# Message stage of a graph network: three gather buffers, edge rows stored from ScalarE's queue, another ReLU order

## The chip, the cores and the metric

The kernel runs on one core of a Trainium2 chip. The metric is the device time of one launch in microseconds, the median of several runs. A separate profiled execution gives the trace. Engines: PE (TensorE), DVE (VectorE), ACT (ScalarE), POOL (GpSimd), SP (SyncE). SP computes nothing: it issues transfers and waits. ACT and POOL have queues for transfers too, and an engine that issues or waits holds up what stands behind in its own program.

## The reference

50000 nodes with 96 features, 50000 edges sorted by destination, in float32. First a mean of normalised neighbours is added to each node (layer 0). Then layer 1:

```python
def _mlp(h, W, b, gamma, beta):
    h = relu(h @ W + b)
    mu = mean(h, axis=0); var = mean(square(h - mu), axis=0)
    return gamma * (h - mu) * rsqrt(var + EPS) + beta
node_feat = _mlp(x, W_node, ...)
edge_feat = _mlp(edge_attr, W_edge, ...)
message = _mlp(concatenate([x[row], x[col], edge_feat], axis=1), W_msg, ...)
return segment_sum(message, col) + node_feat
```

Here x is the layer's normalised input, and the result is added to the features. The message's matmul is split into three products: one of the source node (P), one of the destination node (Q), one of the edge's features (F). P and Q are made per node in an earlier stage and stand in a table in HBM.

## The kernel before

The stages run one after another: setup, plan, mean (layer 0, and the P, Q and node table), message, finish. The change touches `message_phase` alone, which runs from about 1071 to 1818 us of the trace.

It works on 79 groups (`GROUPS`) of 640 (`GE`) edges and as many nodes. For each group j of edges:

- POOL gathers the P rows of the edges' source nodes into `got`, with 5 indirect DMAs of 128 rows. `got` has 2 buffers: group j waits until the store of group j - 2 has landed (`rows_stored`).
- PE and ACT make the edge features: `edge_features` (PE), `edge_relu` (ACT, in two parts), `edge_products` (PE, ten passes into `ps_f`).
- DVE adds both in `finish_rows`, once the gathers have landed, and tells `rows_ready`.
- SP stores the 640 rows to `edge_rows2` in HBM (`store_edges`).

Then, some groups later, for each group g of nodes (8 bins of 80):

- SP loads Q and the node rows (`load_q_y`) and, with starts that it reads into registers, for each bin 128 edge rows from `edge_rows2` (`load_rows`, into `er`, a ring of R = 3). It needs the stores of the groups up to g + 1, and it waits for the last two of those semaphores, for the aggregation (`agg_mm`) and for the squares (`sq_ready`) of group g - 3.
- DVE builds one-hot matrices (`relative`, `one_hot`); PE turns them (`turn_hot`), ACT copies them (`take_hot`), PE spreads Q to the edges (`expand_q`), DVE adds (`add_q`), ACT takes the ReLU (`message`) and the square (`square`), PE sums the messages by node (`aggregate`), ACT copies the sums (`take_sums`) and stores them (`store_sums`, from `s_t` with 2 buffers). All but the loads go in two halves h = 0 and 1.

Edge groups run ahead of node groups by `LEAD2` = 5. The order of the work is written by hand in a `step` for each engine. A step holds U = 6 groups. `pipe` writes steps 0, 11, 12 and the last group out, and steps 1 to 10 are a hardware loop, 60 groups, whose register values cost instructions of their own (`sp_wait` also counts `sp_turn` there). POOL's program is written out whole. In SP's step a group is: `load_q_y` of the next group, then `load_ea` (edge attributes) and `store_edges`, then `load_rows` of the group after next. In ACT's step: `take_hot` 0, of the last group `take_sums` 1, `store_sums` and `square` 1, then `take_hot` 1, `message` 0, `edge_relu` 0, `message` 1, `edge_relu` 1, `square` 0, `take_sums` 0.

Of the kernel before, what the change touches and what calls it, by code (L numbers as in the profile page):

```python
# [10 lines left out]
P = 128  # L11
N = 50000
E = 50000
C = 96
# [1605 lines left out]
def message_phase(nc, v):  # L1620
# [18 lines left out]
    with ExitStack() as st:  # L1639
# [6 lines left out]
        def bank(name, n=1):  # L1646
            return st.enter_context(nc.psum_tensor(name + "mq", [P, n * 512], F32))

        got = sb("got", [P, 2, WP2, ROW])
        ea = sb("ea", [32 * R, GE])  # L1650
        ef = sb("ef", [P, GE])
        er = sb("er", [P, R, BW, ROW])
# [3 lines left out]
        q = sb("q", [P, 2, QW])  # L1656
        y = sb("y", [P, 2, WP2, C])
        sq, acc = sb("sq", [P, HALF, C]), sb("acc", [P, HALF, C])
        s_t = sb("s_t", [SROWS, 2, GE])
        s_sum = v.s_sum  # L1660
        ps_t, ps_q, ps_s, ps_f, ps_ef = bank("ps_t", 2), bank("ps_q", 2), bank("ps_s", 2), bank("ps_f"), bank("ps_ef")

        ea_in = [sem(f"ea_in{r}") for r in range(R)]
        rows_in = [sem(f"rows_in{r}") for r in range(R)]
        q_in, y_in, gathered, rows_stored, s_stored = ([sem(f"{n}{u}") for u in range(2)] for n in (
            "q_in", "y_in", "gathered", "rows_stored", "s_stored"))
        (ef_mm, ef_relu, f_mm, rows_ready, base_set, rel_ready, rel_low, hot_ready, t_mm, hot_t_ready, q_mm, added, msg_ready,
         agg_mm, s_ready, sq_ready, acc_done, y_scaled, y_done) = (sem(n) for n in (
             "ef_mm", "ef_relu", "f_mm", "rows_ready", "base_set", "rel_ready", "rel_low", "hot_ready", "t_mm", "hot_t_ready", "q_mm",
# [36 lines left out]
        with nc.Block() as block:  # L1706
            @block.sync
            def _(sp):
                def sp_wait(sem_, value):
                    wait(sp, sem_, value)  # L1710
                    if not isinstance(value, int):
                        sp.sem_inc(sp_turn, 1)

                def load_ea(i, u):
                    r = u % R
                    sp_wait(ef_mm, 2 * (number(i, u) - R) + 2)
                    n = E - (GROUPS - 1) * GE if is_end(i, u) else GE
                    sp.dma_start(ea[32 * r:32 * r + ED, 0:n], v.ea_t[:, bass.ds(number(i, u) * GE, n)]).then_inc(ea_in[r], 16)

                def store_edges(i, u):  # L1720
                    j = number(i, u)
                    sp_wait(rows_ready, j + 1)
                    sp.dma_start(v.edge_rows2[bass.ds(j * GE, GE), :].rearrange("(k p) c -> p k c", p=P), got[:, u % 2, :, :]
                                 ).then_inc(rows_stored[u % 2], 16)

                def load_q_y(i, u):
                    g = number(i, u)
                    sp_wait(q_mm, 2 * (g - 1))
                    sp.dma_start(q[0:BIN, u % 2, 0:BW * C].rearrange("p (w c) -> p w c", c=C), v.pqy_tab[bass.ds(g * GE, GE), C:2 * C].rearrange("(w n) c -> n w c", n=BIN)
                                 ).then_inc(q_in[u % 2], 16)  # L1730
                    sp_wait(y_done, g - 1)
                    k = NWIN - WP2 * (GROUPS - 1) if is_end(i, u) else WP2
                    sp.dma_start(y[:, u % 2, 0:k, :], v.pqy_tab[bass.ds(g * GE, k * P), 2 * C:3 * C].rearrange("(w p) c -> p w c", p=P)
                                 ).then_inc(y_in[u % 2], 16)

                def load_rows(i, u):
                    g = number(i, u)
                    r = u % R
                    _, first_rows = nc.values_load_multi_w_load_instructions(
                        v.bin_starts[0:1, bass.ds(BW * g, BW)], engines=(sp.engine,), min_val=0, max_val=E,  # L1740
                        skip_runtime_bounds_check_because="sums of counts of E edges are at most E")
                    need = at(i, u, BIN_LEAD - 1)
                    if not exists(*need):
                        need = (STEPS, 0)
                    for a in (need, at(*need, -1)):
                        sp_wait(rows_stored[a[1] % 2], 16 * (times(*a, 2) + 1))
                    sp_wait(agg_mm, 2 * (g - R) + 2)
                    sp_wait(sq_ready, 2 * (g - R) + 2)
                    for w in range(BW):
                        sp.dma_start(er[:, r, w, :], v.edge_rows2[bass.ds(first_rows[w], P), :]).then_inc(rows_in[r], 16)  # L1750

                def edge_loads(i, u):
                    if exists(*at(i, u, 2)):
                        load_ea(*at(i, u, 2))
                    if exists(*at(i, u, -1)):
                        store_edges(*at(i, u, -1))

                sp.wait_ge(prepared, 1)
                load_ea(0, 0)
                load_ea(0, 1)  # L1760
                for u in range(LEAD2):
                    edge_loads(0, u)
                    if u == LEAD2 - 2:
                        load_q_y(0, 0)
                        load_rows(0, 0)
                load_rows(0, 1)

                def step(i):
                    for u in groups(i):
                        if exists(*at(i, u, 1)):  # L1770
                            load_q_y(*at(i, u, 1))
                        if exists(*at(i, u, LEAD2 - 1)):
                            edge_loads(*at(i, u, LEAD2))
                        if exists(*at(i, u, 2)):
                            load_rows(*at(i, u, 2))
                pipe(sp, step)
                for u in range(2):
                    sp.wait_ge(rows_stored[u], 16 * ((GROUPS + 1 - u) // 2))

            @block.gpsimd  # L1780
            def _(pool):
                for j in range(GROUPS):
                    wait(pool, rows_stored[j % 2], 16 * (j // 2))
                    for k in range(WP2):
                        c = j * WP2 + k
                        pool.indirect_dma_start(got[:, j % 2, k, 0:C], None, p_rows[:, :],  # L1786
                                                bass.IndirectOffsetOnAxis(ap=v.src3[:, c:c + 1], axis=0)).then_inc(gathered[j % 2], 16)

            @block.vector
            def _(dve):  # L1790
                for w in range(BW):
                    dve.memset(base[:, w:w + 1], float(w * BIN))
                for u in range(2):
                    dve.memset(got[:, u, :, C:A1], 1.0)
                    dve.memset(q[64:P, u, :], -1e30)
                    dve.memset(hot_t[64:P, u, :], 0.0)
                    dve.memset(s_t[C:SROWS, u, :], 1.0)
                    dve.memset(q[0:64, u, BW * C:], 0.0)
                    dve.memset(hot[:, u, :], 0.0)
                dve.memset(ef[C:P, :], 1.0)  # L1800
# [6 lines left out]
                def finish_rows(i, u):  # L1807

                    j = number(i, u)
                    wait(dve, gathered[u % 2], 16 * WP2 * (times(i, u, 2) + 1))  # L1810
                    dve.tensor_copy(got[:, u % 2, :, A1], v.dst_f[:, bass.ds(j * WP2, WP2)])
                    wait(dve, f_mm, j + 1)
                    rows = got[:, u % 2, :, 0:C]
                    dve.tensor_tensor(rows, rows, ps_f[:, 0:WP2 * C].rearrange("p (k c) -> p k c", k=WP2), ALU.add).then_inc(rows_ready, 1)

                def relative(i, u):
# [161 lines left out]
            def _(act):  # L1978
                def edge_relu(i, u, part):
# [3 lines left out]
                    wait(act, f_mm, j)  # L1983
                    act.activation(ef[0:C, lo:hi], ps_ef[0:C, 0:hi - lo], ACT.Relu, bias=v.be).then_inc(ef_relu, 1)  # L1984

                def take_hot(i, u, h):
                    g = number(i, u)
                    wait(act, t_mm, 2 * g + h + 1)
# [15 lines left out]
                def take_sums(i, u, h):  # L2004
                    g = number(i, u)
                    wait(act, agg_mm, 2 * g + h + 1)
                    if h == 0:
                        wait(act, s_stored[u % 2], 16 * times(i, u, 2))
                    act.sem_inc(act_turn, 1)
                    act.activation(s_t[0:A1, u % 2, h * HALF * BIN:(h + 1) * HALF * BIN], ps_s[0:A1, h * 512:h * 512 + HALF * BIN],  # L2010
                                   ACT.Identity, accum_out=s_sum[:, bass.ds(2 * g + h, 1)]).then_inc(s_ready, 1)

                def store_sums(i, u):
                    g = number(i, u)
                    wait(act, s_ready, 2 * g + 2)
                    act.sem_inc(act_turn, 1)
                    act.dma_start(v.st_tab[bass.ds(g, 1), :, :].rearrange("a r n -> r (a n)"), s_t[:, u % 2, :]).then_inc(s_stored[u % 2], 16)

                act.wait_ge(prepared, 1)
                for u in range(LEAD2):  # L2020
                    edge_relu(0, u, 0)
                    edge_relu(0, u, 1)

                def step(i):
                    for u in groups(i):
# [3 lines left out]
                        if last:  # L2029
                            take_sums(*last, 1)  # L2030
                            store_sums(*last)
                            square(*last, 1)
                        take_hot(i, u, 1)
                        message(i, u, 0)
                        if more:
                            edge_relu(*more, 0)
                        message(i, u, 1)
                        if more:
                            edge_relu(*more, 1)
                        square(i, u, 0)  # L2040
                        take_sums(i, u, 0)
                pipe(act, step)
                take_sums(STEPS, 0, 1)
                store_sums(STEPS, 0)
                square(STEPS, 0, 1)
                for u in range(2):
                    act.wait_ge(s_stored[u], 16 * ((GROUPS + 1 - u) // 2))


def finish_phase(nc, v):  # L2050
# [198 lines left out]
```

## Time and profile before

| What | us |
|---|---|
| Median of 3 runs (1932.36 to 1946.16) | 1942.5 |
| Profiled execution | 1956.76 |
| Its span, first to last instruction | 1955.1 |
| PE busy (77% of the span) | 1513.1 |
| DVE busy (59%) | 1160.4 |
| ACT busy (48%) | 933.6 |
| POOL busy (43%) | 831.8 |

Busy times are unions of the instructions of an engine; PE's are modelled at their ends and hold some waiting. Transfers are listed by queue: `SPq`, `ACTq` and so on mark what an engine's sequencer issues, and such instructions do not count as busy. "Idle before" an instruction is the time in which its engine did nothing, with what ended it. The DMA share is the mean busy share of the core's 16 DMA engines; packets overlap, so that it is no exact measure of how full they are. The granted TensorE clock is given as a share of full speed.

### The profile page before, as it was taken

To read this page: it belongs to the slowest core of one execution; us is meant where nothing else is said; L and a number is where in the kernel's file an instruction comes from. 1 tells how busy PE (TensorE), PEld (TensorE's weight loads), DVE (VectorE), ACT (ScalarE), POOL (GpSimd) and SP (SyncE) were. 2 spreads that over 40 slices of the span, in tenths; PEclk is the share of its full clock that TensorE was granted. 3 is DMA by queue.
4 is the path that set the end of the run, shared out by engine and by line. 5 is a ranking of instruction groups with operands and counts; after the bars stand their busy time and mean duration, and the time that the engine had idled before them with its cause. 6 is when DMAs were issued, how large, how long until landed. Compare 5 with 4: busy or idle time off the path is not lost. (4 is left out here: it accounts for less than half of the span.)

```text
span 1955.1 us, 41580 instructions
## 1 busy us (share of the span) xinstructions
PE 1513.1 (77%) x8932; PEld 1139.0 (58%) x8932; DVE 1160.4 (59%) x4078; ACT 933.6 (48%) x2267; POOL 831.8 (43%) x849
## 2 busy tenths in 40 slices
PE   6888324088888888888886798888888898898793
PEld 2222012076676776776775476666666676677793
DVE  5777595167756767777753265555555555566451
ACT  6999600045535555555542255555555554555000
POOL 1000100746646666666620565555555555552000
PEclk9999975589969999999975699999999999998897
DMA  4555490368767888888872598988888888898899
GB/s 138 184 181 175 148 27 1 91 187 235 223 185 230 234 229 241 236 231 235 233 172 65 111 200 185 192 179 186 185 180 185 190 183 182 190 209 169 243 354 273
DMA packets 544815, 365.31 MB, mean 187 GB/s; under 512 B 404767, under 2 KB 505891, under 8 KB 544712
## 3 DMA queue, kind: packets, MB, share of 16 engines
q1 hardware_dynamic: 454502, 263.30, 54.3%
q0 software_dynamic: 28592, 58.30, 12.8%
q10 hardware_dynamic: 61618, 42.71, 7.7%
q14 instruction: 85, 0.70, 0.1%
q8 instruction: 18, 0.29, 0.1%
HBM read 203.90 MB, written 160.21 MB: 186 GB/s over the span
## 5 line engine op out<-in xcount | busy, mean ns | idle before, releaser
L1421 POOL DMA_INDIRECT gotmp<-h_tab,idxmp x400 | 411.7, 1029 | 344.9 <-DMA edge_rows<-gotmp 130.3
L1786 POOL DMA_INDIRECT gotmq<-pqy_tab,shared x395 | 394.7, 999 | 382.7 <-DMA edge_rows<-gotmq 212.1
L1552 PE MATMUL ps_omp<-w_cat,htmp 97*128 97x288 f32 x784 | 236.1, 448 | 70.3 <-ACT htmp L1605 69.6
L1533 PE MATMUL ps_aggmp<-ermp,hotmp 96*128 96x97 f32 x1568 | 204.9, 288 | 67.5 <-DVE hotmp L1460 67.5
L1533 PEld LDWEIGHTS ps_aggmp<-ermp,hotmp 96*128 96x128 f32 x1568 | 207.4, 206 | 79.3 <-issue 67.8
L1552 PEld LDWEIGHTS ps_omp<-w_cat,htmp 97*128 97x128 f32 x784 | 151.8, 204 | 133.2 <-ACT htmp L1605 52.0
L376 PE MATMUL ps_e<-x,w_e 4*96 4x500 f32 x200 | 177.2, 1056 | 38.5 <-DMA x<-in_ea_t 38.2
L1935 PEld LDWEIGHTS ps_qmq<-qmq,hot_tmq 128*128 128x128 f32 x1264 | 160.6, 199 | 66.9 <-ACT hot_tmq L1990 59.1
L1935 PE MATMUL ps_qmq<-qmq,hot_tmq 128*128 128x128 f32 x1264 | 189.2, 295 | 10.1 <-ACT hot_tmq L1990 7.3
L1916 PE MATMUL ps_fmq<-w_ef,efmq 128*128 128x128 f32 x790 | 135.0, 310 | 62.0 <-ACT efmq L1984 61.7
L1611 ACT ACTIVATE mommp<-mommp,eps 128x4 f32<-128x4 f32 x98 | 29.1, 297 | 321.3 <-DVE mommp L1494 317.4
L1996 ACT ACTIVATE ermq<-ermq 128x384 f32<-128x384 f32 x158 | 82.6, 523 | 204.4 <-DVE ermq L1844 203.9
L1916 PEld LDWEIGHTS ps_fmq<-w_ef,efmq 128*128 128x128 f32 x790 | 107.6, 205 | 103.5 <-ACT efmq L1984 72.4
L1945 PE MATMUL ps_smq<-hotmq,ermq 128*97 128x97 f32 x1264 | 146.6, 262 | 21.7 <-ACT ermq L1996 21.2
L1851 DVE TENSOR_TENSOR accmq<-accmq,sqmq 128x384 f32<-128x384 f32 x158 | 88.2, 558 | 111.2 <-ACT sqmq L2002 111.0
L1588 ACT ACTIVATE xnmp<-x,minemp 128x96 f32 (+1 forms) x392 | 150.2, 461 | 0.5 <-DVE minemp L1502 0.5
L1945 PEld LDWEIGHTS ps_smq<-hotmq,ermq 128*97 128x97 f32 x1264 | 132.3, 175 | 29.9 <-ACT ermq L1996 29.4
L399 ACT ACTIVATE x<-x,mom 128x96 f32<-128x96 f32 x391 | 144.0, 456 | 2.2 <-DVE mom L329 2.0
L376 PEld LDWEIGHTS ps_e<-x,w_e 4*96 4x96 f32 x200 | 47.6, 263 | 166.6 <-issue 108.1
L1907 PE MATMUL ps_efmq<-eamq,w_e 32*96 32x384 f32 (+1 forms) x316 | 129.0, 489 | 14.5 <-DMA eamq<-in_ea_t 11.1
L1460 DVE TENSOR_TENSOR hotmp<-relmp,line 96x1024 f32<-96x1024 f32 x98 | 119.4, 1218 | 0.0
L1990 ACT ACTIVATE hot_tmq<-ps_tmq 81x512 f32<-81x512 f32 x158 | 92.7, 586 | 50.6 <-PE ps_tmq L1924 49.0
(192 smaller groups left out, 2367.6 us busy)
## 6 DMA issues: line engine op xcount, KB each, us to landing
pqy_tab<-pqymp SPq DMA_DIRECT2D x98, 576.0 KB
ermq<-edge_rows SPq DMA_DIRECT2D x632, 49.0 KB
ermp<-edge_rows SPq DMA_DIRECT2D x392, 73.5 KB
st_tab<-s_tmq ACTq DMA_DIRECT2D x79, 280.0 KB
s_tfin<-st_tab SPq DMA_DIRECT2D x79, 280.0 KB, 5.5
edge_rows<-gotmp SPq DMA_DIRECT2D x100, 196.0 KB
edge_rows<-gotmq SPq DMA_DIRECT2D x79, 245.0 KB, 5.2
qmq<-pqy_tab SPq DMA_DIRECT2D x79, 240.0 KB
```

The costliest lines, as they stand in the source:

```text
L376: pe.matmul(ps_e[j % BANKS][0:C, 0:CHUNK], v.w_e[0:ED, :], attr[:, u, j - sum(SHARE[:u]), :], start=True, stop=True).then_inc(e_mm, 1)
L399: op = act.activation(xout[0:rows, u, r * C:(r + 1) * C], xin[0:rows, u, r * C:(r + 1) * C], ACT.Relu, scale=mom[0:rows, u, 6, r:r + 1], b ...
L1421: pool.indirect_dma_start(got[:, u, k, 0:C], None, v.h1_tab[:, :], bass.IndirectOffsetOnAxis(ap=idx[:, u, 0, k:k + 1], axis=0)).then_inc(g ...
L1460: dve.tensor_tensor(hot[:, u, :, :], rel[:, u, :].unsqueeze(2).to_broadcast([WP_E, RS, P]), v.line[0:WP_E, :].unsqueeze(1).to_broadcast([W ...
L1533: m = pe.matmul(ps_agg[:, u * 512 + w * A1:u * 512 + (w + 1) * A1], hot[:, u, w * SLOTS + r, :], er[:, u, w, r * ROW:r * ROW + A1], start= ...
L1552: m = pe.matmul(ps_o[:, w * 512:w * 512 + 3 * C], ht[:, u, w * P:(w + 1) * P], v.w_cat[:, :], start=True, stop=True)
L1588: op = act.activation(xn[:, u, w, :], v.x1[:, bass.ds(g * W * C + w * C, C)], ACT.Identity, scale=mine[:, u, w:w + 1], bias=mine[:, u, W + ...
L1786: pool.indirect_dma_start(got[:, j % 2, k, 0:C], None, p_rows[:, :], bass.IndirectOffsetOnAxis(ap=v.src3[:, c:c + 1], axis=0)).then_inc(ga ...
L1907: pe.matmul(ps_ef[0:C, 0:hi - lo], v.w_e[32 * r:32 * r + 32, :], ea[32 * r:32 * r + 32, lo:hi], start=True, stop=True).then_inc(ef_mm, 1)
L1916: m = pe.matmul(ps_f[:, k * C:k * C + WIDE], ef[:, k * P:(k + 1) * P], v.w_ef[:, :], start=True, stop=True)
L1935: m = pe.matmul(ps_q[:, h * 512 + w * C:h * 512 + w * C + WIDE], hot_t[:, h, w * P:(w + 1) * P], q[:, u % 2, c:c + WIDE], start=True, stop ...
L1945: m = pe.matmul(ps_s[0:A1, h * 512 + w * BIN:h * 512 + w * BIN + NODES], er[:, u % R, h * HALF + w, 0:A1], hot[:, u % 2, c:c + NODES], sta ...
```

## The change

`got` gets three buffers (R) instead of two, and its semaphores go by three. `s_t` has one buffer instead of two: the first half's copy of a group waits until the sums of the group before have landed. `store_edges` moves from SP to ACT: in the step it stands behind `square` 1 of the last group and ahead of `take_hot` 1, and it works on the group that DVE has just finished (g + 4). In the part ahead of the step it stands behind the ReLUs of the next group. `load_rows` waits for three store semaphores instead of two. In ACT's step the second `edge_relu` part stands ahead of the second `message` part. The wait for the last stores is ACT's instead of SP's.

```diff
-        got = sb("got", [P, 2, WP2, ROW])
+        got = sb("got", [P, R, WP2, ROW])
...
-        s_t = sb("s_t", [SROWS, 2, GE])
+        s_t = sb("s_t", [SROWS, GE])
...
-                def store_edges(i, u):
-                    j = number(i, u)
-                    sp_wait(rows_ready, j + 1)
-                    sp.dma_start(v.edge_rows2[bass.ds(j * GE, GE), :].rearrange("(k p) c -> p k c", p=P), got[:, u % 2, :, :]
-                                 ).then_inc(rows_stored[u % 2], 16)
...
-                    for a in (need, at(*need, -1)):
-                        sp_wait(rows_stored[a[1] % 2], 16 * (times(*a, 2) + 1))
+                    for a in (at(*need, -d) for d in range(R)):
+                        if exists(*a):
+                            sp_wait(rows_stored[a[1] % R], 16 * (times(*a, R) + 1))
...
-                    if exists(*at(i, u, -1)):
-                        store_edges(*at(i, u, -1))
...
-                    wait(pool, rows_stored[j % 2], 16 * (j // 2))
+                    wait(pool, rows_stored[j % R], 16 * (j // R))
...
+                def store_edges(i, u):
+                    j = number(i, u)
+                    wait(act, rows_ready, j + 1)
+                    act.sem_inc(act_turn, 1)
+                    act.dma_start(v.edge_rows2[bass.ds(j * GE, GE), :].rearrange("(k p) c -> p k c", p=P), got[:, u % R, :, :]
+                                  ).then_inc(rows_stored[u % R], 16)
...
                     if h == 0:
-                        wait(act, s_stored[u % 2], 16 * times(i, u, 2))
+                        wait(act, s_stored, 16 * g)
...
                 for u in range(LEAD2):
                     edge_relu(0, u, 0)
                     edge_relu(0, u, 1)
+                    if u:
+                        store_edges(0, u - 1)
...
                             square(*last, 1)
+                        if exists(*at(i, u, LEAD2 - 1)):
+                            store_edges(*at(i, u, LEAD2 - 1))
                         take_hot(i, u, 1)
                         message(i, u, 0)
                         if more:
                             edge_relu(*more, 0)
-                        message(i, u, 1)
                         if more:
                             edge_relu(*more, 1)
+                        message(i, u, 1)
```

## Rows read from the trace of the kernel before

**Rows 1.** Busy time by stretch: us, engines with busy us and instructions, clock, DMA share, GB/s.
```profile
core 0: us, PE busy (x) PEld busy (x) DVE busy (x) ACT busy (x) POOL busy (x), PEclk, DMA share, GB/s
1450.00:1550.00 100.00, 85.05 (x587) 67.63 (x587) 56.96 (x146) 52.78 (x132) 56.53 (x57) 0.97 0.87 187
1550.00:1650.00 100.00, 85.79 (x578) 68.80 (x578) 54.41 (x137) 51.74 (x129) 51.84 (x53) 0.93 0.86 182
1650.00:1750.00 100.00, 89.69 (x619) 71.26 (x618) 59.40 (x153) 55.60 (x138) 59.20 (x59) 0.97 0.90 195
```

**Rows 2.** Waits, 1150 to 1700 us: who, for what, us in total, times, longest.
```profile
POOL gotmq L1786 <- DMA edge_rows<-gotmq: 173.5, 60, 5.5
ACT ermq L1996 <- DVE ermq L1844: 161.8, 99, 5.6
DVE gotmq L1811 <- DMA gotmq<-pqy_tab,shared: 102.7, 60, 3.4
...
PE ps_fmq L1916 <- ACT efmq L1984: 58.7, 48, 4.2
DVE relmq L1826 <- DMA ermq<-edge_rows: 44.7, 28, 4.1
```

**Rows 3.** Waits of SP's queue, 1150 to 1700 us, all of them.
```profile
SPq L1712 <- DVE gotmq L1814: 0.4, 1, 0.4
SPq L1729 <- PE ps_qmq L1935: 0.2, 1, 0.2
```

**Rows 4.** Timeline of SP's queue: start us, us, engine, line, operation.
```profile
1302.93 0.36 SPq L1718 DMA_DIRECT2D eamq<-in_ea_t  x1
...
1311.63 0.36 SPq L1718 DMA_DIRECT2D eamq<-in_ea_t  x1
1312.24 0.41 SPq L1723 DMA_DIRECT2D edge_rows<-gotmq  x1
1314.31 3.98 SPq L1750 DMA_DIRECT2D ermq<-edge_rows  x8
1318.55 0.33 SPq L1729 DMA_DIRECT2D qmq<-pqy_tab  x1
...
1319.98 0.66 SPq L1718 DMA_DIRECT2D eamq<-in_ea_t  x1
...
1323.05 3.95 SPq L1750 DMA_DIRECT2D ermq<-edge_rows  x8
1330.80 0.33 SPq L1729 DMA_DIRECT2D qmq<-pqy_tab  x1
```

**Rows 5.** Lines 1729 and 1739 by themselves: ns min/median/max, first and last start.
```profile
L1729 SPq FUSED_REGOPS  x60: 51/58/91, 1162.6 to 1704.4; - x60
...
L1739 SPq TENSOR_LOAD <-bin_starts x79: 525/929/1835, 1101.5 to 1796.1; - x79
```

**Rows 6.** The tiles got and s_t by themselves: ns min/median/max; landing in us.
```profile
L1786 POOL DMA_INDIRECT gotmq<-pqy_tab,shared x395: 938/944/1429, 1071.8 to 1774.2; - x198
L1794 DVE MEMSET gotmq<- x2: 62/62/62, 1071.4 to 1074.5; 128x5 f32 x2
...
DMA to landing us min/median/max: 3.3/5.2/7.4
...
L1797 DVE MEMSET s_tmq<- x2: 592/592/592, 1073.1 to 1076.2; 16x640 f32 x2
```

**Rows 7.** Timeline of ACT and DVE through one group.
```profile
1306.92 0.42 ACT L2010 ACTIVATE s_tmq<-ps_smq 97x320 f32<-97x320 f32 x1
...
1309.29 0.66 DVE L1814 TENSOR_TENSOR gotmq<-gotmq,ps_fmq 128x480 f32<-128x480 f32 x1
1309.47 0.36 ACTq L2017 DMA_DIRECT2D st_tab<-s_tmq  x1
1309.94 0.53 ACT L2002 ACTIVATE sqmq<-ermq 128x384 f32<-128x384 f32 x1 [0.69 <-ACT s_tmq L2010]
1310.37 0.57 ACT L1990 ACTIVATE hot_tmq<-ps_tmq 81x512 f32<-81x512 f32 x1
...
1314.37 0.52 ACT L1996 ACTIVATE ermq<-ermq 128x384 f32<-128x384 f32 x1 [2.37 <-DVE ermq L1844]
...
1315.56 0.42 ACT L2010 ACTIVATE s_tmq<-ps_smq 97x320 f32<-97x320 f32 x1
```

**Rows 8.** SP's queue in the unrolled part, and its longest wait, 1708 to 1805 us.
```profile
1714.66 0.40 SPq L1723 DMA_DIRECT2D edge_rows<-gotmq  x1
...
1729.13 0.42 SPq L1729 DMA_DIRECT2D qmq<-pqy_tab  x1
...
1736.45 0.42 SPq L1729 DMA_DIRECT2D qmq<-pqy_tab  x1
...
1762.66 0.51 SPq L1723 DMA_DIRECT2D edge_rows<-gotmq  x1
...
SPq L1723 <- DVE gotmq L1814: 5.0, 3, 3.3
```

**Rows 9.** Waits, 1072 to 1160 us, the start of the stage.
```profile
DVE gotmq L1811 <- DMA gotmq<-pqy_tab,shared: 25.2, 8, 7.6
POOL gotmq L1786 <- DMA edge_rows<-gotmq: 20.5, 9, 7.6
```

More of the change, by code:

```diff
@@ L1664, in message_phase @@
         rows_in = [sem(f"rows_in{r}") for r in range(R)]
-        q_in, y_in, gathered, rows_stored, s_stored = ([sem(f"{n}{u}") for u in range(2)] for n in (
-            "q_in", "y_in", "gathered", "rows_stored", "s_stored"))
+        gathered, rows_stored = ([sem(f"{n}{r}") for r in range(R)] for n in ("gathered", "rows_stored"))
+        q_in, y_in = ([sem(f"{n}{u}") for u in range(2)] for n in ("q_in", "y_in"))
+        s_stored = sem("s_stored")
         (ef_mm, ef_relu, f_mm, rows_ready, base_set, rel_ready, rel_low, hot_ready, t_mm, hot_t_ready, q_mm, added, msg_ready,
@@ L1776, in _ @@
                 pipe(sp, step)
-                for u in range(2):
-                    sp.wait_ge(rows_stored[u], 16 * ((GROUPS + 1 - u) // 2))
             @block.gpsimd
@@ L1782, in _ @@
                 for j in range(GROUPS):
-                    wait(pool, rows_stored[j % 2], 16 * (j // 2))
+                    wait(pool, rows_stored[j % R], 16 * (j // R))
                     for k in range(WP2):
                         c = j * WP2 + k
-                        pool.indirect_dma_start(got[:, j % 2, k, 0:C], None, p_rows[:, :],
-                                                bass.IndirectOffsetOnAxis(ap=v.src3[:, c:c + 1], axis=0)).then_inc(gathered[j % 2], 16)
+                        pool.indirect_dma_start(got[:, j % R, k, 0:C], None, p_rows[:, :],
+                                                bass.IndirectOffsetOnAxis(ap=v.src3[:, c:c + 1], axis=0)).then_inc(gathered[j % R], 16)
             @block.vector
@@ L1792, in _ @@
                     dve.memset(base[:, w:w + 1], float(w * BIN))
+                for r in range(R):
+                    dve.memset(got[:, r, :, C:A1], 1.0)
+                dve.memset(s_t[C:SROWS, :], 1.0)
                 for u in range(2):
-                    dve.memset(got[:, u, :, C:A1], 1.0)
                     dve.memset(q[64:P, u, :], -1e30)
                     dve.memset(hot_t[64:P, u, :], 0.0)
-                    dve.memset(s_t[C:SROWS, u, :], 1.0)
                     dve.memset(q[0:64, u, BW * C:], 0.0)
@@ L1809, in finish_rows @@
                     j = number(i, u)
-                    wait(dve, gathered[u % 2], 16 * WP2 * (times(i, u, 2) + 1))
-                    dve.tensor_copy(got[:, u % 2, :, A1], v.dst_f[:, bass.ds(j * WP2, WP2)])
+                    wait(dve, gathered[u % R], 16 * WP2 * (times(i, u, R) + 1))
+                    dve.tensor_copy(got[:, u % R, :, A1], v.dst_f[:, bass.ds(j * WP2, WP2)])
                     wait(dve, f_mm, j + 1)
-                    rows = got[:, u % 2, :, 0:C]
+                    rows = got[:, u % R, :, 0:C]
                     dve.tensor_tensor(rows, rows, ps_f[:, 0:WP2 * C].rearrange("p (k c) -> p k c", k=WP2), ALU.add).then_inc(rows_ready, 1)
@@ L2007, in take_sums @@
                     if h == 0:
-                        wait(act, s_stored[u % 2], 16 * times(i, u, 2))
+                        wait(act, s_stored, 16 * g)
                     act.sem_inc(act_turn, 1)
-                    act.activation(s_t[0:A1, u % 2, h * HALF * BIN:(h + 1) * HALF * BIN], ps_s[0:A1, h * 512:h * 512 + HALF * BIN],
+                    act.activation(s_t[0:A1, h * HALF * BIN:(h + 1) * HALF * BIN], ps_s[0:A1, h * 512:h * 512 + HALF * BIN],
                                    ACT.Identity, accum_out=s_sum[:, bass.ds(2 * g + h, 1)]).then_inc(s_ready, 1)
@@ L2016, in store_sums @@
                     act.sem_inc(act_turn, 1)
-                    act.dma_start(v.st_tab[bass.ds(g, 1), :, :].rearrange("a r n -> r (a n)"), s_t[:, u % 2, :]).then_inc(s_stored[u % 2], 16)
+                    act.dma_start(v.st_tab[bass.ds(g, 1), :, :].rearrange("a r n -> r (a n)"), s_t[:, :]).then_inc(s_stored, 16)
                 act.wait_ge(prepared, 1)
@@ L2045, in _ @@
                 square(STEPS, 0, 1)
-                for u in range(2):
-                    act.wait_ge(s_stored[u], 16 * ((GROUPS + 1 - u) // 2))
+                act.wait_ge(s_stored, 16 * GROUPS)
+                for r in range(R):
+                    act.wait_ge(rows_stored[r], 16 * ((GROUPS + R - 1 - r) // R))
 def finish_phase(nc, v):
```

## The prediction, made before the result was known

> **What bounds the kernel now.** I read the stage table first, then the waits of the stretch in which the message loop runs, then the queue of SyncE (SP) by itself, because no engine in the table is full. In the stage table TensorE (PE) is busy 85 to 90 us of 100, DVE 54 to 59, ACT 52 to 56, POOL 52 to 59, and the DMA engines stand at 0.86 to 0.90 [rows 1]. The list of waits [rows 2] shows that everybody waits for transfers or for one another: POOL 173.5 us for the store that frees its gather buffer, DVE 102.7 us for gathers and 44.7 us for the sorted rows, ACT 161.8 us for DVE. The one that never waits is SP's queue: in 550 us it waits 0.6 us in all [rows 3]. So the bound is the queue that issues. The timeline shows how it is filled [rows 4]: eight loads of sorted rows take 3.98 us, then q, y, edge attributes and the edge store, then a load of eight registers (median 0.93 us [rows 5]), without a free place; the edge-attribute loads start 8.70 and 8.35 us apart. Once in six groups there is a hole: the last row load ends at 1327.00 and the next q load starts at 1330.80, 3.80 us, where the same step took 0.26 us at 1318.29. This is the loop's branch. Sixty groups are issued between 1162.6 and 1704.4 us [rows 5], 541.8 / 59 = 9.18 us a group, or 55.1 us for six. The other engines follow SP.
>
> The gather ring is the second cycle, and it is close. DVE finished its rows at 1309.95, SP stored them only at 1312.24 [rows 7, 4]: 2.3 us in which the rows were ready and SP was not. A store lands 5.2 us after issue (3.3 to 7.4), and one gather instruction takes 0.94 us [rows 6]; five with gaps of 0.3 are 6.1 us. From 1714.7 on the loop is unrolled and SP is cheaper; there the stores go out at 1714.66 and 1762.66, six groups of 8.00 us, and SP waits 5.0 us for DVE [rows 8]. With two buffers 8.0 us a group is thus what the ring allows when SP has room.
>
> **The change, part by part.**
> 1. The edge store leaves SP. From the end of the edge-attribute issue (1311.99) to the end of the store (1312.65) SP spends 0.66 us a group, its wait, register work and issue [rows 4].
> 2. The row loads wait for three buffers' stores instead of two. From 1312.65 to 1314.31 SP spends 1.66 us, of which the register load is 0.93 [rows 4, 5]; the rest, 0.73 us, is four waits with their registers, 0.18 each at most, and nothing at least if a wait shares an instruction. I take 0.15. The stores themselves are not late: they go out in ACT's place one iteration ahead. Net for SP: 0.66 - 0.15 = 0.51 us a group; ends 0.48 and 0.66. The hole of the loop stays as it is.
> 3. Loop: 60 groups x 0.51 = 31 us. Because SP never waits there, this comes off the path whole, until another engine is full.
> 4. Third gather buffer. POOL's 173.5 us of waiting goes, and with it DVE's 102.7. In the loop I cost this at nothing: SP is the bound, and the cover is its queue. It matters where SP is not full, at both ends. At the start DVE waits 25.2 us for gathers in eight times and POOL 20.5 us for stores [rows 9], but the products of the first five groups come from PE alone, ACT in turn with it; only the wait from the third group on can go. In ACT's place a store of the start stands behind the next group's ReLUs, which can take the gain back. One memset of 0.59 us ahead of it all goes, for one of 0.06 [rows 6]. I take 5 us together (0 to 12). At the end 12 groups run at 8.00 us; SP's own work there is the 7.32 us from 1729.13 to 1736.45 less the store's 0.4 [rows 8], but PE was busy 0.897 of the time [rows 1]. I take 0.3 us a group, 4 us (0 to 10).
> 5. ACT gets the store: a wait, registers, an issue of 0.41 us (SP's own row; ACT's for its other store is 0.36 [rows 4, 7]), behind the second half's square and ahead of the second hot_t copy. The square (0.53 us) covers most; the copy followed at 0.43 us, so it starts 0.2 to 0.7 us later, I take 0.4. It stands in a chain: hot_t, PE, DVE, message. Queued behind the waiting store are the hot_t copy and all later work of ACT; its rows were ready at 1309.95 and ACT would ask at about 1310 [rows 7], so the wait is nothing or a few tenths. As SP is the bound, 0.4 us in a chain that has slack costs nothing; if the slack is gone it is 60 x 0.4 = 24 us (rival 1).
> 6. ReLU order. ACT idled 2.37 us for DVE ahead of the second message part, and the second edge ReLU stood behind it; PE waited 58.7 us for that ReLU in 48 places [rows 7, 2]. In the new order this goes, about 1 us in those groups. Where DVE is early, the message is held instead for at most PE's edge product (some 1 us). Net gain of the compute chain 0 to 1 us a group, which pays for part 5; nothing of the total while SP is the bound.
> 7. One buffer for the sums, and the wait for the edge stores at the end moved from SP to ACT (nothing: they landed groups before). The first half's sums must wait until the last store has landed. From issue (1309.47) to that copy (1315.56) is 6.09 us [rows 7]. The landing of this store has no row; the nearest is the edge store's, 3.3 to 7.4 us, median 5.2 [rows 6]. At 5.2 it costs nothing, at 7.4 it costs 1.3 us. I take nothing.
>
> Sum: 31 + 5 + 4 = 40 us, less 5 for groups in which compute and not SP is late now that the two are close (an estimate, a tenth of a microsecond over some 50 groups): 35 us. The profiled execution took 1956.8 us for a span of 1955.1 and becomes 1922; the median of the runs is 14 us lower, 1942.5, and becomes 1907.5. I forecast 1907.
>
> SP's queue does nothing but issue, so a page and a row can be weighed here. The Trainium skill (DMA: Bandwidth & Descriptors, "Issuing engines are not separate DMA queues") says that DMAs started from several engines run on the same 16 DMA engines, and that spreading them saves sequencer time only, usually small beside the transfer. By that rule the change would be worth nothing wherever transfers are the bound. The row says that here the sequencer's time is the bound (rival 3 is the case where it isn't).
>
> **Rivals.**
> Rival 1, compute takes over (0.20). ACT's 0.4 us lands on the chain and the chain already takes the 8.0 us of the unrolled part: 8.4 x 6 = 50.4, and part of SP's 3.8 us hole stays uncovered, some 2.5: 53 us against 55.1. Ten passes save 20 us or less, the ends nothing: 1925 to 1935. For it: PE's 85 to 90 us of 100. Against: PE's "busy" holds waits for ReLU, and DVE waits for gathers in every group.
> Rival 2, slower (0.07). The sums' store lands late, because the edge store now follows it in ACT's queue and shares the DMA engines with the row loads. The cycle is landing + the 2.55 us from the first half's copy (1306.92) to the next issue (1309.47) [rows 7]. It decides from a mean landing of 9.2 - 2.55 = 6.6 us; at 7.4, the edge store's longest, a group takes 9.95 us, 0.77 x 79 = 61 us more: 2003; at 7.0, 1972. Against: the median of 5.2.
> Rival 3, the DMA engines are the bound (0.08). The share is 0.87 at 9.18 us a group, so it would reach 1 at 8.0; I need 8.6, 0.93. If small packets queue before that, row loads land later as SP issues earlier, and nothing comes: 1935 to 1945. Against: the shares of the stage stood at 0.90 where groups ran at 8.0 to 8.4 us.
> Rival 4, the loop's hole goes too (0.10). SP's loop gets shorter by the store's instructions. If that is enough to end the 3.5 us hole (3.80 less the usual 0.26), ten passes save up to 35 us more; I count 27 of it, since SP at 9.18 - 0.51 - 0.58 = 8.1 us a group stands level with the 8.0 of the unrolled part: 1880. For it: no other queue shows such a hole. Against: three or so instructions of about fifty a group go.
> The Trainium skill (Runtime: NRT & Kernel Launch, "Instruction fetch mechanics") has a taken branch stall when its target lies outside the window of two pages held; by it the hole stays while the body is long, and ACT's grown body might earn one. The trace agrees in that the longest loop, SP's, is the one with the hole.
>
> **How the numbers follow.** The forecast's own case (0.55) is a gain of 25 to 50 us, 1892 to 1918. The range takes in rival 1 and most of rival 4: 1880 to 1936; outside are rival 2, half of rival 3 and some of rival 4. One per cent, 19 us, is about what a measurement can tell from nothing: faster needs less than 1923. Faster: 0.55 + 0.10 + 0.09 of rival 1 = 0.74. Same: the rest of rival 1 and rival 3, 0.19. Slower: 0.07.
>
> **What would show it.** SP's timeline: q load to q load 7.9 us inside a pass, still a hole of 3 us once in six. POOL's wait for stores gone. PE's wait for the edge ReLU near nothing. Stores out of ACT's queue. No wait of ACT's sums copy for a landing. It is wrong if SP starts to wait for PE or ACT in many groups, or if ACT's wait ahead of the hot_t copy grows.

## The result

The kernel takes 1856.8 us (median of 3 runs, 1855.04 to 1859.34) against 1942.5; the ratio is 0.958 with an interval of 0.953 to 0.962. The forecast was 1907 with a range of 1880 to 1936: the sign is right, the size is not, and the time lies outside the range. A second measurement of each unchanged kernel, beside the kernel before on the same chip, gave 0.959 (0.952 to 0.965) for the kernel after and 1.002 (0.997 to 1.007) for the kernel before against itself. Some executions of a kernel are slower than its others whatever the code; the times here and below are medians of all, the ratios leave the slow ones out.

The loop of the message stage can be read in two rows. SP's loop ends with a branch, ten times; from the first to the last are nine passes of six groups. Columns: line, engine, operation, count, ns min/median/max, first and last start in us. Of the kernel before, with the first instruction of the loop and the sums' stores:

```profile
L1691 SPq FUSED_REGOPS  x10: 50/50/56, 1162.4 to 1660.8; - x10
L1691 SPq COMPARE_BRANCH  x10: 48/50/53, 1216.4 to 1712.9; - x10
...
L2017 ACTq DMA_DIRECT2D st_tab<-s_tmq x79: 322/323/410, 1121.4 to 1814.9; - x79
```

Of the kernel after, with the first instruction of the loop, the q loads, the sums' stores and the first memset of the stage:

```profile
L1692 SPq FUSED_REGOPS  x10: 50/50/56, 1128.2 to 1565.8; - x10
L1692 SPq COMPARE_BRANCH  x10: 40/45/50, 1179.6 to 1613.3; - x10
...
L1724 SPq FUSED_REGOPS  x60: 60/65/80, 1128.4 to 1605.6; - x60
...
L2018 ACTq DMA_DIRECT2D st_tab<-s_tmq x79: 322/341/389, 1090.1 to 1712.1; - x79
...
L1787 DVE MEMSET gotmq<- x3: 62/62/62, 1042.0 to 1042.1; 128x5 f32 x3
```

A pass falls from (1712.9 - 1216.4) / 9 = 55.17 us to (1613.3 - 1179.6) / 9 = 48.19 us; a group takes (1605.6 - 1128.4) / 59 = 8.09 us, 9.18 before [rows 5]. From the stage's first memset to the last branch are 571.3 us where 641.5 were [rows 6 has the first memset], 70 us less, and the part behind it, to the last store of the sums, is 98.8 us instead of 102.0. So the change is worth some 73 us in its stage. The rest of the distance between the two profiles lies ahead of the stage, in code that is the same: the first memset stands at 1042.0 us instead of 1071.4. That is not the change. In the two kernels measured again it stands at 1060.3 (before) and 1059.7 (after), with spans of 1947.3 and 1869.4, 78 us apart, on two chips. The granted clock ahead of the stage goes with it. The same 3530 matmuls, from 343 us to the stage's first memset, in columns as in [rows 1], of the profile of before and then of after:

```profile
343.00:1071.00 728.00, 567.89 (x3530) 475.54 (x3530) 447.60 (x2088) 341.87 (x785) 411.66 (x400) 0.88 0.71 203
```

```profile
343.00:1042.00 699.00, 535.64 (x3530) 448.25 (x3530) 447.39 (x2096) 341.56 (x785) 412.84 (x400) 0.94 0.74 211
```

In the kernels measured again the mean over the same work is 0.91 (before) and 0.90 (after). Over all 17 profiles the memset comes, within a few us, later the longer the clock stood at half ahead of it, from 1042.0 us with 128 us of half clock (counted from 300 us on) to 1073.5 with 206. Longer stretches at half clock came in kernels with either code, so below I compare passes first and whole times second.

SP's queue around the branch, of the kernel after (compare [rows 4]):

```profile
1318.56 1.17 SPq L1719 DMA_DIRECT2D eamq<-in_ea_t  x1
1321.10 3.97 SPq L1746 DMA_DIRECT2D ermq<-edge_rows  x8
1325.80 0.34 SPq L1724 DMA_DIRECT2D qmq<-pqy_tab  x1
```

The row loads end at 1325.07 and the next q load starts at 1325.80, 0.73 us, where 3.80 us stood before. The hole at the branch is gone. I had said that it stays. The hole comes only where the branch is taken: behind the tenth and last branch of the kernel before the next instruction starts after 0.05 us, behind the other nine after 2.5 to 3.4 us.

A stretch and the waits of the kernel after; the waits are those of 1150 to 1600 us (450 us; compare [rows 1, 2]):

```profile
1450.00:1550.00 100.00, 90.81 (x669) 72.51 (x668) 64.05 (x161) 59.13 (x150) 63.49 (x63) 1.00 0.89 208
```

```profile
POOL gotmq L1779 <- DMA edge_rows<-gotmq: 96.4, 54, 4.9
ACT efmq L1978 <- PE ps_efmq L1901: 90.8, 55, 1.7
...
DVE relmq L1820 <- DMA ermq<-edge_rows: 63.2, 36, 4.0
...
PE ps_qmq L1929 <- ACT hot_tmq L1991: 26.9, 66, 0.5
ACT ermq L1997 <- DVE ermq L1838: 21.7, 17, 2.9
```

PE's wait for the edge ReLU and DVE's for gathers have left the list. POOL still waits for stores: with three buffers it runs ahead until the ring is full. SP's queue has no wait at all in these 450 us. The share of the DMA engines is 0.89 where 0.87 stood.

### The profile page after: what moved, and what is told of

It is laid out like the page before. It is cut to its first block and busy times, and to the rows that moved or that the text cites. A ratio compares the mean times of both kernels' runs of the same rounds, so it can differ in the third digit from the quotient of the medians.

```text
span 1853.5 us, 41718 instructions
## 1 busy us (share of the span) xinstructions
PE 1446.5 (78%) x8932; PEld 1083.6 (58%) x8932; DVE 1161.7 (63%) x4078; ACT 930.5 (50%) x2267; POOL 843.2 (45%) x849
## 5 line engine op out<-in xcount | busy, mean ns | idle before, releaser
L1779 POOL DMA_INDIRECT gotmq<-pqy_tab,shared x395 | 404.9, 1025 | 274.8 <-DMA edge_rows<-gotmq 121.0
L1552 PE MATMUL ps_omp<-w_cat,htmp 97*128 97x288 f32 x784 | 223.6, 430 | 70.3 <-ACT htmp L1605 70.3
L1533 PE MATMUL ps_aggmp<-ermp,hotmp 96*128 96x97 f32 x1568 | 193.5, 278 | 67.2 <-DVE hotmp L1460 67.2
L1533 PEld LDWEIGHTS ps_aggmp<-ermp,hotmp 96*128 96x128 f32 x1568 | 195.9, 196 | 78.1 <-issue 67.4
L1978 ACT ACTIVATE efmq<-ps_efmq,cols 96x384 f32<-96x384 f32 (+1 forms) x158 | 81.8, 518 | 157.7 <-PE ps_efmq L1901 157.7
L1939 PE MATMUL ps_smq<-hotmq,ermq 128*97 128x97 f32 x1264 | 136.0, 250 | 7.5 <-ACT ermq L1997 6.5
L1939 PEld LDWEIGHTS ps_smq<-hotmq,ermq 128*97 128x97 f32 x1264 | 123.9, 165 | 13.4 <-ACT ermq L1997 11.6
L1910 PEld LDWEIGHTS ps_fmq<-w_ef,efmq 128*128 128x128 f32 x790 | 99.2, 200 | 30.0 <-issue 30.0
L297 POOL DMA_DIRECT2D h_tab<-x x39 | 21.1, 541 | 206.1 <-ACT x L399 206.1
L1910 PE MATMUL ps_fmq<-w_ef,efmq 128*128 128x128 f32 x790 | 114.8, 295 | 0.0
```

The source lines that it names most:

```text
L1533: m = pe.matmul(ps_agg[:, u * 512 + w * A1:u * 512 + (w + 1) * A1], hot[:, u, w * SLOTS + r, :], er[:, u, w, r * ROW:r * ROW + A1], start= ...
L1552: m = pe.matmul(ps_o[:, w * 512:w * 512 + 3 * C], ht[:, u, w * P:(w + 1) * P], v.w_cat[:, :], start=True, stop=True)
L1779: pool.indirect_dma_start(got[:, j % R, k, 0:C], None, p_rows[:, :], bass.IndirectOffsetOnAxis(ap=v.src3[:, c:c + 1], axis=0)).then_inc(ga ...
L1910: m = pe.matmul(ps_f[:, k * C:k * C + WIDE], ef[:, k * P:(k + 1) * P], v.w_ef[:, :], start=True, stop=True)
L1939: m = pe.matmul(ps_s[0:A1, h * 512 + w * BIN:h * 512 + w * BIN + NODES], er[:, u % R, h * HALF + w, 0:A1], hot[:, u % 2, c:c + NODES], sta ...
```

## The experiments

Theory A: SP's queue is the bound; the gain is the store's time in it and the hole at the branch, which hangs on the length of SP's loop. Rivals: B, the compute chain (the ReLU order); C, the ring of gather buffers. The table has all runs. "Body" is the number of SP's instructions that the trace records from one branch to the next, the pass is taken from the branch rows as above, the ratio is to the kernel before on the same chip.

| Kernel | Body | Pass, us | Time, us | Ratio |
|---|---|---|---|---|
| before | 300 | 55.17 | 1942.5 | 1 |
| before, measured again | 300 | 55.53 | 1944.6 | 1.002 (0.997 to 1.007) |
| before, 128 instructions ahead of the loop | 300 | 55.68 | 1950.4 | 1.005 (1.001 to 1.010) |
| before + ReLU order | 300 | 55.51 | 1950.7 | 1.005 (1.001 to 1.008) |
| before + store on ACT | 274 | 47.51 | 1868.7 | 0.962 (0.957 to 0.967) |
| before + attribute loads on ACT | 276 | 48.53 | 1892.0 | 0.973 (0.964 to 0.983) |
| after | 279 | 48.19 | 1856.8 | 0.958 (0.953 to 0.962) |
| after, measured again | 279 | 48.19 | 1866.0 | 0.959 (0.952 to 0.965) |
| after, store back on SP | 305 | 55.88 | 1941.1 | 0.999 (0.994 to 1.003) |
| after, old ReLU order | 279 | 48.26 | 1864.5 | 0.957 (0.949 to 0.965) |
| after, 128 instructions ahead | 279 | 47.03 | 1860.1 | 0.959 (0.953 to 0.964) |
| after + 3 in the body | 282 | 48.03 | 1855.8, 1892.1 | none |
| after + 6, ahead of the row loads | 285 | 52.13 | 1901.8 | 0.982 (0.971 to 0.993) |
| after + 6, ahead of the q load | 285 | 52.40 | 1906.1 | 0.984 (0.977 to 0.991) |
| after + 12 | 291 | 52.31 | 1906.7 | 0.982 (0.975 to 0.990) |
| after + 24 | 303 | 52.36 | 1908.5 | 0.985 (0.977 to 0.993) |
| after + attribute loads on ACT | 251 | 46.26 | 1844.1 | 0.948 (0.942 to 0.953) |

**The parts one at a time.** The order alone:

```diff
-                        message(i, u, 1)
                         if more:
                             edge_relu(*more, 1)
+                        message(i, u, 1)
```

> The kernel before with the new ReLU order of ACT alone. Theory A (SP's queue is the bound, and the gain is its 0.5 us a group and the loop's hole): SP's loop is untouched, so its passes stay at 55.1 us with the hole of 3.8 us, and the time stays at 1942 us within 5; PE's wait for the edge ReLU goes. Theory B (the compute chain of PE, ACT and DVE was a bound too, and the order freed it): passes of 52 us or less, 1915 us or less.

```profile
L1691 SPq COMPARE_BRANCH  x10: 48/50/53, 1203.3 to 1702.9; - x10
```

```profile
ACT efmq L1984 <- PE ps_efmq L1907: 83.9, 60, 2.3
...
PE ps_smq L1945 <- ACT ermq L1996: 40.9, 51, 1.7
```

The pass stays, 55.51 us. PE no longer waits for the ReLU, but ACT now waits 83.9 us for PE, and PE waits 40.9 us for the message part that the ReLU holds up (12.2 us in the kernel before). The wait changed its place. Theory B falls: the order alone brings nothing.

The move alone, with two gather buffers, two sums buffers and the old order (the store as in the change's diff, with `u % 2`):

> The kernel before with the edge store moved to ACT's queue alone: two gather buffers, two sums buffers, the old order. Theory A (SP's queue is the bound): SP's loop loses the store, a pass falls by at least 3.1 us, and the hole goes if it hangs on the length of SP's loop: 48 to 49.5 us a pass, 1865 to 1885 us. Theory C (the ring of two gather buffers takes over at once, since the unrolled part ran at 8.0 us a group and POOL waited in every group): 50 us a pass or more, 1890 us or more.

```profile
L1691 SPq COMPARE_BRANCH  x10: 40/45/45, 1205.5 to 1633.1; - x10
```

47.51 us a pass: the whole gain of the loop is here, and C falls too. The two gather buffers don't take over. The start is longer: from the first memset (1059.0) to the first branch (1205.5) are 146.5 us, 137.6 in the kernel after. Not all of that need be the buffers', since with three of them and the old order (below) it is 141.3 us; which part costs what there isn't shown.

The kernel after with the store back in SP's queue, and all the rest kept:

```diff
+                    if exists(*at(i, u, -1)):
+                        store_edges(*at(i, u, -1))
```

> The kernel after with the edge store back in SP's queue, where it stood before; three gather buffers, one sums buffer and the new order are kept. Theory A: SP's queue is as full as before, plus one wait a group: passes of 55 us or a little more, the hole is back, 1935 to 1950 us. Theory C (the third buffer brought the gain): passes near 48.5 us, under 1880 us.

```profile
L1692 SPq COMPARE_BRANCH  x10: 48/50/53, 1201.1 to 1704.0; - x10
```

55.88 us: three buffers and the new order give nothing in the loop while SP issues the store. The old order in the kernel after:

> The kernel after with the old ReLU order of ACT. Theory A: SP is still the bound at 8.0 us a group and the order is worth 0.2 us a group at most: 1857 to 1870 us. Theory B (after the change the compute chain is level with SP, and PE is busy 93 us of 100): PE's wait for the edge ReLU, 1 us in most groups, comes on top: 1890 us or more.

48.26 us a pass in the mean (single ones 46.7 to 50.1), ratio 0.957: the order is worth nothing that can be measured here, with the store on SP or on ACT.

**The hole: length or place.** Extra instructions are increments of a semaphore that nobody waits for.

```diff
                 def load_q_y(i, u):
                     g = number(i, u)
+                    if not isinstance(i, int):
+                        for _ in range(4):
+                            sp.sem_inc(sp_turn, 1)
```

> The kernel after with four semaphore increments more a group in SP's loop (nothing waits for them): its body grows from 279 to 303 recorded instructions, above the 300 of the kernel before. If SP is still the bound, 24 instructions of 0.06 to 0.07 us add 1.5 us a pass, 15 us in all. Theory L (the hole at the loop's branch hangs on the body's length): a hole of some 3 us comes back on top, together 4 to 5 us a pass, 1895 to 1905 us. Theory P (it hangs on where the body lies, or on something else the change did): 1872 us or less. If SP is not the bound any more: 1857 us.

And 128 of them ahead of the loop, in either kernel:

> The kernel after with 128 semaphore increments of SP ahead of its loop: the loop body keeps its length and lies 128 instructions further on. They take some 8 us of SP once, at a place where SP has slack or not: up to 8 us. Theory L (length decides): no hole, 1857 to 1866 us. Theory P (place decides): a hole of 2.5 to 3.4 us may come in each of ten passes, 1885 us or more.

> The kernel before with 128 semaphore increments of SP ahead of its loop: 300 instructions in the body as before, 128 further on. Theory L (length decides): the hole of 2.5 to 3.4 us stays in every pass, 1940 to 1952 us. Theory P (place decides): the hole may go, 1910 to 1920 us.

At 303 the hole is back, and 128 instructions ahead neither bring it (at 279) nor take it (at 300). They do something that none of the theories had: with 279 and 128 ahead a pass is 47.03 us, where both profiles of the kernel after have 48.19. SP waits 6.7 us there for ACT's squares in 18 places, and the median of its register load is 0.70 us instead of 0.93. It is one profile, and the cause is open, so 1 us a pass can come and go with the body unchanged. Then with two and one instead of four a group:

> The kernel after with two semaphore increments more a group in SP's loop: 291 recorded instructions in the body, between the 279 without the hole and the 300 with it. The increments cost 12 x 0.065 = 0.8 us a pass if SP is the bound, 8 us in all. Theory L (length decides) with the limit above 291: 1865 us, no hole. With the limit below 291: a hole of 2.5 to 3.6 us a pass and about 0.9 us more behind it, 1900 us.

> The kernel after with one semaphore increment more a group in SP's loop: 285 recorded instructions. 0.4 us a pass if SP is the bound. Theory L: 1861 us without the hole, 1895 us with it; together with the kernel of 291 it brackets the limit.

Both have it. The increments stood at the body's start, so that their place was still open; the next two have them ahead of the row loads, in all six groups or in three.

```diff
                     sp_wait(sq_ready, 2 * (g - R) + 2)
+                    if not isinstance(i, int):
+                        sp.sem_inc(sp_turn, 1)
```

> The kernel after with one semaphore increment more a group in SP's loop, just ahead of the row loads and not at the body's start: 285 recorded instructions. Theory L (the number decides): the hole is there as with 285 before, passes of 52.3 us, 1895 to 1910 us. Theory Q (the increments at the body's start made it): no hole, passes of 48.5 us, 1861 us.

> The same in the first three groups of the body only: 282 recorded instructions. Theory L: either passes of 48.3 us or of 52.3 us, with nothing between; it halves the bracket. A hole that grows with the number of instructions would give some 50 us.

With 285, SP's queue from the last row loads of a pass, and its branches:

```profile
1253.29 4.02 SPq L1748 DMA_DIRECT2D ermq<-edge_rows  x8
1262.29 0.34 SPq L1724 DMA_DIRECT2D qmq<-pqy_tab  x1
```

```profile
L1692 SPq COMPARE_BRANCH  x10: 45/49/53, 1205.7 to 1674.9; - x10
```

With 282:

```profile
1231.82 0.88 SPq L1748 DMA_DIRECT2D ermq<-edge_rows  x2
1233.44 0.34 SPq L1724 DMA_DIRECT2D qmq<-pqy_tab  x1
```

```profile
L1692 SPq COMPARE_BRANCH  x10: 40/45/50, 1184.9 to 1617.2; - x10
```

The distance from the last row load to the next q load is 1262.29 - 1257.31 = 4.98 us with 285 instructions and 1233.44 - 1232.70 = 0.74 us with 282, and a pass is 52.13 against 48.03 us. Three instructions cost 4.1 us a pass. It is a step, not a slope: 285, 291 and 303 all take 52.1 to 52.4 us.

One rival is left, TensorE's clock, which goes with the hole: from the first branch to the last its mean is 0.93 to 0.97 in all nine profiles with the hole and 0.99 to 1.00 in the eight without. With 285 and with 282, then one pass of the kernel with 285:

```profile
1205.70:1674.90 469.20, 416.33 (x2919) 333.36 (x2918) 280.66 (x704) 260.76 (x650) 274.58 (x272) 0.96 0.84 195
```

```profile
1184.90:1617.20 432.30, 397.54 (x2916) 317.13 (x2915) 279.33 (x703) 259.08 (x648) 278.78 (x270) 1.00 0.89 211
```

```profile
1416.04:1467.77 51.73, 44.47 (x325) 35.31 (x324) 30.80 (x78) 28.80 (x72) 30.40 (x30) 1.00 0.83 197
```

The pass at full clock throughout still takes 51.73 us, and the one just ahead of it, at 0.90, takes 53.24; in the kernel before with the new order a pass at full clock takes 55.88. So the passes are long with the hole also where the clock does not dip, and the clock is not what makes the step.

The Trainium skill (Runtime: NRT & Kernel Launch, "Instruction fetch mechanics") says that a taken branch whose target is outside the pages held makes the engine wait for a fetch. SP's runs agree with that in kind, since only its long bodies have the hole, and only behind a taken branch; which page is held when isn't shown by any of them. Nor does the step hold for every engine: TensorE's loop, matmuls and weight loads together, has 727 recorded instructions (of which the last row shows 649), and the next one starts before the branch (0.2 us) has ended.

**Another transfer.** If the length of SP's body and the time that SP needs for it are what matters, moving another transfer does it too. In the kernel before, the store stays with SP, and ACT issues the attribute loads behind the second edge ReLU, where their buffer is free without a wait:

```diff
                         if more:
                             edge_relu(*more, 1)
+                            if exists(*at(i, u, LEAD2 + R)):
+                                load_ea(*at(i, u, LEAD2 + R))
```

> The kernel before with the edge attributes' loads, not the edge store, moved from SP's loop to ACT: the body falls from 300 to some 270 recorded instructions, the store stays in SP's queue, with two gather buffers and the old order. Theory L with SP's queue as the bound: no hole (3.9 us a pass) and 0.6 us a group less (3.6 us): 47.5 to 48.5 us a pass, 1865 to 1880 us. Theory C (the store's own move matters, since it frees the gather ring): 51 us a pass or more, 1900 us or more.

```profile
L1691 SPq COMPARE_BRANCH  x10: 40/45/50, 1215.0 to 1651.8; - x10
```

```profile
SPq L1712 <- DVE gotmq L1815: 14.3, 24, 1.3
```

48.53 us a pass, as A said; the whole time, 1892, is above what I expected, with the first memset of the stage at 1073.5. Here SP does wait for DVE's rows, 14.3 us in 450, and DVE 84.7 us for gathers: with SP shorter the ring of two comes close, and a third buffer might start to have a use; no run has it with this edit and the store on SP. The same edit in the kernel after:

> The kernel after with the loads of the edge attributes moved from SP's loop to ACT's queue too, behind the second edge ReLU, where their buffer is free without a wait. SP loses 0.6 us a group more, ACT gains an issue of 0.3 to 0.4 us. Theory A (SP is still the bound at 8.0 us a group): 3 us a pass less, 1825 to 1835 us. Theory D (after the change PE, ACT and DVE are level with SP, since in two kernels without the hole SP waited 1 us a pass at 46.7 to 47.2 us): 46.5 us a pass at best, 1840 to 1850 us, and SP's queue begins to wait. Theory E (ACT's issue falls into the chain of the compute engines): slower than 1857 us.

```profile
L1692 SPq COMPARE_BRANCH  x10: 40/45/50, 1190.7 to 1607.0; - x10
```

```profile
SPq L1713 <- ACT sqmq L2008: 39.8, 45, 1.3
```

```profile
1450.00:1550.00 100.00, 93.94 (x696) 75.60 (x697) 66.53 (x168) 62.91 (x156) 66.93 (x65) 1.00 0.98 216
```

SP has some 3.6 us less to do in a pass (an estimate, 0.6 us a group), and the pass falls by 1.9. SP now waits for ACT's squares, in 45 places: the compute engines are level with it (D). The DMA engines are at 0.98 too, so that which of the two sets the pace here isn't separated. At 1844.1 us this is the fastest kernel of the study; its ratio to the kernel before is 0.948 (0.942 to 0.953).

**The kernels themselves again,** for the stage ahead:

> The kernel before, unchanged: for its own spread and for the mean stage, which the change does not touch and which took 721.7 us in the profile of before and 691.5 in that of after, with the granted clock at 0.72 and 1.00 between 540 and 600 us. Theory S (the clock's dips there fall by chance): the stage's time differs from one execution to the next, and the total lies anywhere from 1930 to 1957 us. Theory K (something of the kernel's code decides it): 721 us again, as in every profile of kernels with the code of before.

> The kernel after, unchanged: for its spread, and for the mean stage, which took 691.5 to 694.3 us in three kernels and 708 to 722 us in seven. Theory S (the clock's dips in that stage fall by chance): the stage takes 708 us or more in some profiles of this kernel too, and its runs spread over 15 us or more. Theory K (the code decides): 691 to 694 us again and a narrow spread.

This bears out theory S: the first memset of the message stage stands at 1071.4 and 1060.3 us in two profiles of the kernel before and at 1042.0 and 1059.7 in two of the kernel after, and the runs of the latter spread from 1854.3 to 1888.0 us.

## Why the prediction was wrong

**The bound** was right. SP's queue never waited in the loop of the kernel before (0.6 us in 550) or of the kernel after, and only kernels that take a transfer out of it are clearly faster. In three kernels of 47.0 to 48.3 us a pass it does wait, 4.5 to 6.7 us in 450, so that after the change the compute engines are close behind it.

**Part 1, 2, 3** (0.51 us a group, 31 us) is about right. The kernel before and the kernel after with 285 both have the hole: 55.17 - 52.13 = 3.04 us a pass, 0.51 us a group, with six increments against it (0.57 with the 55.53 us of the kernel before measured again). The store by itself, with three waits for stores on both sides, is 55.88 - 52.13 = 3.75 us a pass, 0.63 a group, where I read 0.66.

**The step that failed** is the sentence that the hole of the loop stays as it is. I had it as rival 4 with a chance of 0.10, and gave against it that three or so instructions of about fifty go. Of 300 recorded instructions 21 went, and the step lies between 282 and 285. The hole is worth 52.13 - 48.03 = 4.1 us a pass, 37 us in the nine passes that another follows: more than the whole term that I had for the store. I sized it at 3.5 us from one place and counted ten; the instructions just behind the branch are slower as well. The two add up: 10 x 3.04 + 9 x 4.1 = 67 us. From the loop's first instruction to its last branch 550.5 us became 485.1, 65 less.

I also misread the trace behind rival 4, where I called SP's loop, the one with the hole, the longest: TensorE's has 727 recorded instructions to SP's 300, and no hole.

**The handover** of 5 us did not come in the loop, and I had capped rival 4 by the 8.0 us a group of the unrolled part, the ring's floor. With three buffers that floor was not there, and even with two a pass took 47.51 us, 7.9 a group. Compute takes a share only when SP loses a second transfer: 1.9 us a pass instead of 3.6.

**Part 4.** The start gave 4.8 us (from the first memset to the loop's first instruction, 91.0 and 86.2 us) where I said 5, the end 3.2 where I said 4. That the third buffer gave them, as I argued, isn't shown: with the new order alone, and two buffers, the start is 88.4 us, with the move alone 96.5, and with three buffers, the new order and the store on SP 87.7. DVE's wait for gathers is gone. POOL's wait is not, against what I wrote: 96.4 us in 450. SP doesn't wait for it.

**Part 5** was right in size for the copy. ACT's timeline of the kernel after (compare [rows 7]):

```profile
1308.48 0.34 ACTq L2018 DMA_DIRECT2D st_tab<-s_tmq  x1
1308.93 0.52 ACT L2003 ACTIVATE sqmq<-ermq 128x384 f32<-128x384 f32 x1 [0.67 <-ACT s_tmq L2011]
1309.23 0.38 ACTq L1984 DMA_DIRECT2D edge_rows<-gotmq  x1
1309.78 0.59 ACT L1991 ACTIVATE hot_tmq<-ps_tmq 81x512 f32<-81x512 f32 x1 [0.33 <-issue]
...
1314.75 0.42 ACT L2011 ACTIVATE s_tmq<-ps_smq 97x320 f32<-97x320 f32 x1
```

The store is issued while the square runs; the copy follows 0.85 us after the square's start instead of 0.43, the 0.4 us that I took. PE waits 26.9 us for these copies in 450 us, where it waited 2.0 in 550. That this is off the path while SP is full is argued; no run takes it out by itself.

**Part 6** misjudged the order as a gain of 0 to 1 us a group for the compute chain. It trades PE's wait for the ReLU against PE's wait for the message.

**Part 7** was right: the sums' copy comes 6.27 us after the last store's issue and does not wait (rival 2 falls). **Rival 3** falls as well for this change, since the share of the DMA engines is 0.89 at 8.1 us a group, where I had scaled it to reach 1 at 8.0. **Rival 1** may describe what comes next, at 46.3 us a pass, not at 53. The profiles put the change at 73 to 78 us; the medians are 86 apart. The distance is of the size by which the stage ahead differs between executions (1042.0 to 1071.4 us in four profiles), but the runs without a profile don't show where they lost their time.

## What to carry to other kernels

Read the queue of the engine that only issues as one reads any engine: when it never waits it is the first suspect for the bound, whatever the busy table says, and here each of two transfers moved to another queue was worth its issue time, or about half of it once compute was near. Look at its loop's branch too: the hole there, where the other loops had none, came and went with three instructions, all at once. Before an experiment's whole time is believed, compare the stages that were not touched.

## What the runs showed of the hardware

SP's taken loop branch is followed by the next instruction after 0.2 us with up to 282 recorded instructions in the body, and after 2.4 to 4.4 us from 285 on (4.1 us a pass between the two), in both places where extra ones were put; 128 instructions ahead of the loop changed neither the case of 279 nor that of 300. The loops of ACT (184 to 238), DVE (157) and PE (727) never had a hole. So PE's doesn't share SP's limit, and those of ACT and DVE never came up to it.

SP's load of eight registers is elastic. Its median is 0.93 us in both kernels and 0.53 in the one with SP's queue relieved:

```profile
L1734 SPq TENSOR_LOAD <-bin_starts x79: 521/527/2556, 1082.1 to 1684.3; - x79
```

With four increments a group more, its median fell to 0.71, and 291 or 303 instructions took no longer than 285. (It was 0.70 too in the kernel after with 128 instructions ahead of the loop, so the fall isn't shown to come from the increments.) So a queue that shows no wait can still hide some tenths of a microsecond in such a load. What it waits for is open; that it is the transfers issued just ahead of it is only a guess.
